# Transposes in 64-row tiles behind the product with the values, and two subtractions back to back

**Profile.** One profiled execution on the slowest core, in us unless ns is written; L12 is line 12 of the kernel. 1 busy time (PEld: TensorE's weight loads), 2 busy tenths in 40 slices (PEclk: granted clock), 3 DMA queues, 4 the chain that ended last, 5 costly groups with the idle time before them and its releaser, 6 DMA issues.

```text
span 399.7 us, 12550 instructions
## 1 busy us (share of the span) xinstructions
PE 376.0 (94%) x3730; PEld 336.9 (84%) x3730; DVE 344.8 (86%) x1138; ACT 219.9 (55%) x658; POOL 227.4 (57%) x339
## 2 busy tenths in 40 slices
PE   1777989999999999999999999999999999999995
PEld 1555878889989988889989988889988999999984
DVE  2887899999999999999999999999999999896751
ACT  2554566555565666555556666555556566655430
POOL 2513266666555566666555566666555566555552
PEclk9997999999999999999999999999999999999998
DMA  7712101111111111111111111111111111001000
GB/s 182 172 41 41 24 10 35 33 36 36 36 20 23 36 36 33 33 36 36 36 23 27 29 36 34 34 34 36 36 32 24 23 21 22 19 18 21 14 13 29
DMA packets 54869, 14.59 MB, mean 37 GB/s; under 512 B 44962, under 2 KB 54850, under 8 KB 54850
## 3 DMA queue, kind: packets, MB, share of 16 engines
q1 hardware_dynamic: 52130, 13.65, 15.8%
q10 hardware_dynamic: 2720, 0.71, 0.8%
HBM read 10.14 MB, written 4.19 MB: 36 GB/s over the span
## 4 chain that ended last, share of the span: by engine, by line
PE 87%; DVE 5%; issue 2%; SPq 2%; POOL 1%; DMA 1%; ACT 1%; POOLq 0%; DVEq 0%
PE U L388 12%; PE U L390 11%; PE U L389 11%; PE B L504 7%; PE B L365 7%; PE A L406 6%; PE A L405 6%; PE A L404 6%; PE B L397 5%; PE A L353 5%; PE A L374 4%; PE A L336 2%; PE A L477 2%; PE U L494 2%; DMA GU_raw<-in_L_ffn_gate_up_proj 1%
## 5 line engine op out<-in xcount | busy, mean ns | idle before, releaser
L388 PE MATMUL U<-WU_hi,X_hi 128*128 128x384 f32 (+1 forms) x256 | 96.3, 376 | 1.1 <-DVE X_lo L771 0.9
L389 PE MATMUL U<-WU_lo,X_hi 128*128 128x384 f32 (+1 forms) x256 | 87.4, 342 | 0.0
L390 PE MATMUL U<-WU_hi,X_lo 128*128 128x384 f32 (+1 forms) x256 | 87.4, 341 | 0.0
L830 POOL TENSOR_TENSOR GW<-GT,WG 128x384 f32<-128x384 f32 x64 | 52.9, 827 | 52.6 <-DVE WG L763 52.6
L550 ACT ACTIVATE GT<-U 128x192 f32<-128x192 f32 x128 | 42.8, 335 | 65.1 <-PE U L390 63.7
L796 POOL TENSOR_TENSOR rs<-ag,half 128x1 f32<-128x1 f32 x64 | 35.1, 549 | 62.8 <-DVE ag L618 62.8
L834 POOL TENSOR_TENSOR AW<-AU,GW 128x384 f32<-128x384 f32 x64 | 64.3, 1004 | 6.2
L543 ACT ACTIVATE PT<-B 128x512 f32<-128x512 f32 x64 | 38.9, 608 | 31.6 <-PE B L365 31.6
L406 PE MATMUL A<-DN_hi,AT_lo 128*128 128x256 f32 x192 | 54.4, 283 | 0.0
L404 PE MATMUL A<-DN_hi,AT_hi 128*128 128x256 f32 x192 | 54.4, 283 | 0.0
L405 PE MATMUL A<-DN_lo,AT_hi 128*128 128x256 f32 x192 | 54.3, 283 | 0.0
(11 more groups left out here) (81 smaller groups left out, 850.4 us busy)
## 6 DMA issues: line engine op xcount, KB each, us to landing
out<-X SPq DMA_DIRECT2D x32, 128.0 KB, 1.7
X<-in_x SPq DMA_DIRECT2D x28, 128.0 KB, 2.1
VB<-in_ctx SPq DMA_DIRECT2D x128, 16.0 KB, 2.1
GU_raw<-in_L_ffn_gate_up_proj SPq DMA_DIRECT2D x8, 192.0 KB, 4.6
CTX<-in_ctx SPq DMA_DIRECT2D x28, 32.0 KB, 1.8
DN_raw<-in_L_ffn_down_proj SPq DMA_DIRECT2D x8, 96.0 KB, 2.9
X<-in_x ACTq DMA_DIRECT2D x1, 256.0 KB, 2.9
WC_raw<-in_L_xattn_Wc ACTq DMA_DIRECT2D x4, 64.0 KB, 4.4
```

What stands on the lines that cost most here:

```text
L388: pe.matmul(o, X2_hi[:, k, :], WU_hi[:, k, cols], start=(k == 0), stop=False)
L389: pe.matmul(o, X2_hi[:, k, :], WU_lo[:, k, cols], start=False, stop=False)
L390: m = pe.matmul(o, X2_lo[:, k, :], WU_hi[:, k, cols], start=False, stop=(k == KC - 1))
L830: pool.tensor_tensor(GW[:, cols].rearrange("p (g i) -> p g i", i=I), GT[:, cols].rearrange("p (g i) -> p g i", i=I), WG[:, n * h:(n + 1) * ...
```

**Old kernel.**

| | before |
|---|---|
| median of 3 runs | 400.97 us (399.67 to 402.11) |
| profiled execution, its time | 401.46 us |
| its span | 399.7 us |
| TensorE busy, whole span | 376.0 us (94%) |
| VectorE busy, whole span | 344.8 us (86%) |
| ScalarE busy, whole span | 219.9 us (55%) |
| GpSimd busy, whole span | 227.4 us (57%) |
| TensorE busy from 100 to 200 us | 100.00 us |
| VectorE busy from 100 to 200 us | 93.04 us |

**Computes.**

```python
x = x + xattn(layernorm(x), ctx, ctx, Wc, bc)
x = x + ffn(layernorm(x), gate_weight, gate_up_proj, down_proj, merge_groups, dominant_experts)

# xattn: b=64, s=64, 4 groups x 4 heads, head size 16
scores = einsum('bghsd,bgtd->bghst', qh, kh) * scale
probs  = softmax(scores)
out    = einsum('bghst,bgtd->bghsd', probs, vh)
return out.reshape(b, s, 256) @ Wc.T + bc

# ffn: top 8 of 32 experts, their weights summed into 8 groups
act = silu(gate) * up                      # gate, up: x @ gate_up_proj[dominant].T
y   = einsum('tgi,ghi->tgh', act, down_proj[dominant])
out = einsum('tg,tgh->th', w_tg, y)
```

**Patch.** Each 128-row transpose of the queries (two), the keys (one) and the spread reciprocals (two) becomes two transposes of 64 rows each, whose results go to two banks of `A`: banks 1 and 3 for queries and keys, banks 0 and 2 for the reciprocals. All of them now stand behind the product with the values, the reciprocals first, with the waits gathered ahead of that product. ScalarE's copies read from the two banks. VectorE does the second score subtraction right behind the first, ahead of the first gated product. The down projection waits for the copy of the reciprocals.

```diff
--- before.py
+++ after.py
@@ -329,18 +329,23 @@
 
         @block.tensor
         def _(pe):
-            def q_both(p):
-
-                pe.wait_ge(xn1_ready, p + 1)
-                for hp in range(2):
-                    mm = pe.transpose(A[:, 1, hp * P:(hp + 1) * P], xn1[:, hp, :, :].rearrange("p g c -> p (g c)"),
-                                      ident[:, :])
-                mm.then_inc(q_t, 1)
-
-            def k_both(p):
-                pe.wait_ge(cs_ready, p + 1)
-                pe.transpose(A[:, 1, 2 * P:3 * P], CS[:, :, :, :].rearrange("p g a d -> p (g a d)"),
-                             ident[:, :]).then_inc(k_t, 1)
+            def row_tiles(out_of, src_of, n):
+
+                for j in range(n):
+                    for i in range(2):
+                        rows = slice(S * i, S * i + S)
+                        m = pe.transpose(out_of(i, j), src_of(rows, j), ident[rows, rows])
+                return m
+
+            def queries_t():
+                row_tiles(lambda i, j: A[:, 1 + 2 * i, j * S:(j + 1) * S],
+                          lambda rows, j: xn1[rows, j, :, :].rearrange("p g c -> p (g c)"), 2).then_inc(q_t, 1)
+                row_tiles(lambda i, j: A[:, 1 + 2 * i, 2 * S:3 * S],
+                          lambda rows, j: CS[rows, :, :, :].rearrange("p g a d -> p (g a d)"), 1).then_inc(k_t, 1)
+
+            def recs_t():
+                row_tiles(lambda i, j: A[:, 2 * i, D + j * S:D + (j + 1) * S],
+                          lambda rows, j: RB[rows, j, :, :].rearrange("p h d -> p (h d)"), 2).then_inc(r_t, 1)
 
             def score_tiles(p):
 
@@ -464,24 +469,23 @@
                         pe.wait_ge(pt_ready, 2 * v + 2)
                     inner_t(d, 1)
                 if s is not None:
-                    pe.wait_ge(sub_ready, 2 * s + 1)
-                if v is not None:
-                    values(v)
-                prepare(prep[1])
+                    pe.wait_ge(sub_ready, 2 * s + 2)
                 if nxt is not None:
-                    q_both(nxt)
-                    k_both(nxt)
+                    pe.wait_ge(xn1_ready, nxt + 1)
+                    pe.wait_ge(cs_ready, nxt + 1)
                 if v is not None:
                     pe.wait_ge(rb_ready, v + 1)
-                    for hp in range(2):
-                        mm = pe.transpose(A[:, 0, D + hp * P:D + (hp + 1) * P], RB[:, hp, :, :].rearrange("p h d -> p (h d)"), ident[:, :])
-                    mm.then_inc(r_t, 1)
+                    values(v)
+                    recs_t()
+                if nxt is not None:
+                    queries_t()
+                prepare(prep[1])
                 if u is not None:
                     up_piece(u, 2)
                     up_piece(u, 3)
                 if d is not None:
-                    if s is not None:
-                        pe.wait_ge(sub_ready, 2 * s + 2)
+                    if v is not None:
+                        pe.wait_ge(rt_ready, v + 1)
                     down_half(d, 0)
                     down_half(d, 1)
                 if m is not None:
@@ -507,8 +511,9 @@
                 prepare(prep[2])
 
             pe.wait_ge(ident_ready, 1)
-            q_both(0)
-            k_both(0)
+            pe.wait_ge(xn1_ready, 1)
+            pe.wait_ge(cs_ready, 1)
+            queries_t()
             schedule(pe, step)
 
 
@@ -525,13 +530,13 @@
 
             def q_evac(p):
                 act.wait_ge(k_t, p + 1)
-                act.activation(QT[:, :, :, :].rearrange("p hp b t -> p (hp b t)"), A[:, 1, 0:D], ACT.Copy).then_inc(qt_ready, 1)
+                act.activation(QT[:, :, :, :].rearrange("p hp b t -> p b hp t"),
+                               A[:, 1:4:2, 0:2 * S].rearrange("p b (hp t) -> p b hp t", hp=2), ACT.Copy).then_inc(qt_ready, 1)
 
             def k_evac(p):
 
                 for a in range(2):
-                    m = act.activation(KT[:, a, :, :].rearrange("p b k -> p (b k)"), A[:, 1, D:D + P], ACT.Copy,
-                                       scale=own[:, a:a + 1])
+                    m = act.activation(KT[:, a, :, :], A[:, 1:4:2, 2 * S:3 * S], ACT.Copy, scale=own[:, a:a + 1])
                 m.then_inc(kt_ready, 1)
 
             def exps(p, b):
@@ -586,7 +591,9 @@
                     k_evac(nxt)
                 if v is not None:
                     act.wait_ge(r_t, v + 1)
-                    act.activation(RT[:, :], A[:, 0, D:2 * D], ACT.Copy).then_inc(rt_ready, 1)
+                    act.activation(RT[:, :].rearrange("p (hp b t) -> p b hp t", hp=2, b=2),
+                                   A[:, 0:3:2, D:D + 2 * S].rearrange("p b (hp t) -> p b hp t", hp=2),
+                                   ACT.Copy).then_inc(rt_ready, 1)
                 if u is not None:
                     act.wait_ge(ntop_ready, u + 1)
                     act.activation(EX[:, :], LG[:, :], ACT.Exp, bias=ntop[:, 0:1]).then_inc(ex_ready, 1)
@@ -695,11 +702,10 @@
                 if s is not None:
                     score_sub(s, 0)
                 prepare(prep[0])
+                if s is not None:
+                    score_sub(s, 1)
                 if u is not None:
                     gated(u, 0)
-                if s is not None:
-                    score_sub(s, 1)
-                if u is not None:
                     alone(dve)
                     dve.wait_ge(lg_ready, u + 1)
                     dve.max(top8[:, :], LG[:, :]).then_inc(top_ready, 1)
```

More of the change, by code:

```diff
@@ L697, in step @@
                 prepare(prep[0])
-                if u is not None:
-                    gated(u, 0)
                 if s is not None:
@@ L702, in step @@
                 if u is not None:
+                    gated(u, 0)
                     alone(dve)
```

**Effect.** The edit cost 0.56% of the run time.

The changed kernel is slower: 404.12 us (median of 20 runs, 402.32 to 404.42) against 401.73 us for the kernel before in the same session (20 runs, 399.67 to 402.26). The ratio is 1.0056, 95% interval 1.0044 to 1.0068.

What follows compares the result with a forecast made beforehand. TensorE's issue, busy 100.00 of 100 us in the steady state, was taken to set the end. Saving 0.27 us a step, 32 times, gave 8.6 us; with a little off for new waits, 393 us, range 387 to 401.

Steps and rivals of the forecast that it cites:

- the sum: Transposes behind the product with the values: about 0.27 us saved a step, 32 times, 8.6 us, a little off for waits.
- TensorE's own issue sets the end: Steady state: TensorE busy 100.00 of 100 us in a step of about 11.2 us, VectorE next at 93%.
- Five transposes from 0.70 to 0.43 us a step: Behind the values: paired 64-row tiles share the array, five pairs 0.28 us, plus 0.15 us kept.
- That this is 0.27 us on the path, 8.6 us in all: TensorE's steady step: the transposes' saving of about 0.27 us shortens the path setting the end, 32 times.
- the 0.15 us that the first full transposes carry: Behind the values: extra time on the first two of five full transposes, kept in the 0.43 us forecast.
- The new waits look harmless: Values and down projection: awaited work ended earlier, 200.99 against 201.24 and 203.50 against 204.63 us; a little taken off.
- A slower end if each tile costs a full transpose, 414 us: Tiles don't overlap: ten times 0.11 us, 0.4 us more a step; chance of slower by over 0.5%: 0.14.

Runs made afterwards that it cites:

- the first four experiments: Against the changed kernel: old order in first five steps, 400.66 us; preparation alone put back, 403.26; full transposes in new order, 406.17; idle TensorE kept busy, 399.82.

**Why the prediction was wrong.**

The main cause: the loss is made in the first steps, where the pipeline fills, and not in the steady state. In the second step the product with the values waits for the second score subtraction, which there has two weight subtractions of 0.75 us ahead of it. TensorE's preparation of the down weights now comes behind the transposes, and ScalarE's copy and VectorE's subtraction of these weights stand ahead of the work for which the output projection waits. In the profiled runs TensorE stands idle longer (1.72 us instead of 0.73 ahead of the values), its granted clock falls to half earlier (about 27 us instead of 35), and the step from the second to the third scores takes 12.40 us instead of 9.44. With the old order in the first five steps alone, the tiles kept, the kernel took 400.66 us against 401.28 for the kernel before: the loss was gone. That is why the change is slower. Why it gained nothing on the other side, where the sum had 8.6 us, is that of 0.24 us a step saved by the tiles some 0.23 were given back next to them.

- **TensorE's own issue sets the end.** Right in the steady state (100.00 of 100 us busy before and after), but the sum stretched it over all 32 steps. The first steps were not looked at; there TensorE stood idle in between and was at half clock from about 35 to 42 us before the change already.
- **Five transposes from 0.70 to 0.43 us a step.** This was nearly met: the ten tiles take 0.46 us, 46 ns each, and a full transpose repeats every 0.11 us, so they do run side by side. The saving was 0.24 us where the transposes stand.
- **That this is 0.27 us on the path, 8.6 us in all.** Here the sum failed. It kept the 0.15 us that the first full transposes carry behind the product with the values, and put the change back from the row tiles to the full array at nothing. The next full-array matmul took 0.37 us in place of 0.18, and with full transposes in the same order 0.18 again; the values started 0.04 us later behind the work ahead of them. What is left is 0.02 us a step (11.207 to 11.190), 0.35 us over 21 steps. The Trainium skill, "TensorEngine Tiling (Array Packing)", Key Properties, says that a switch of the tiling mode drains TensorE; the 0.19 us behind the tiles agree with it.
- **The new waits look harmless.** The values' new wait for the second subtraction, and the down projection's for the copy of the reciprocals, were taken to cost nothing. This is the step that turned the sign. It was read from one steady step, and there it held: the copy of the reciprocals ended at 206.20 us, the down projection started at 207.27. In the fill it did not hold, because VectorE's and ScalarE's lists have the weights' preparation between the same operations, and the sum had no term for the preparation that TensorE itself now does later. With the values' wait alone put back in the first five steps the kernel took 401.96 us (0.95 us over the kernel before beside it, not 2.39), with the preparation alone put back 403.26 us (1.98 over); only both together gave all of it back.
- **A slower end if each tile costs a full transpose, 414 us.** This was the one way named to a slower end, and it is not how the slower end came about: ten tiles took 0.46 us, 46 ns each. The Trainium skill, "TensorE: Matmul & The Clock Gate", section "LDWEIGHTS (loading the stationary operand)", prices a weight load by its columns; by its formula 128 columns are 107 ns, an estimate of 1.07 us for ten one after another, more than twice the measured time; here the measurement decides.

The clock's share was measured by itself. With idle TensorE kept busy by spare matmuls and no wait taken away, the changed kernel took 399.82 us in place of 404.12 (0.9954 of the kernel before in place of 1.0056), and from the output projection to the next scores 1.93 us in place of 3.71. A like filling took the kernel before to 398.58 us. In the profiled executions the delay at the sixth scores fell from 2.82 to 1.33 us, so about half of it is clock and half is waiting. Runs at one mean granted clock, 0.996, say the same of the waiting: 399.92 to 400.21 us for the changed kernel with the spare matmuls (six runs), 398.54 to 398.83 for the kernel before with them (four). The kernel before, with nothing added, shows how the time goes with the clock: of its 29 runs beside the first four experiments, the three with a mean granted clock of 0.996 took 398.35 to 399.58 us, and the twelve with 0.983 took 401.42 to 402.50. The split is less sure than the cause: by all runs the filled kernels lie 0.97 us apart (each beside its own runs of the kernel before) or 1.24 (by the medians as they are), and the mean clock differs from run to run (0.978 to 0.986 in the changed kernel's 20).

**What to carry to other kernels.**

Read a reordering in the prologue's steps too, with the prologue's extra work in the lists of every engine: a wait that is met early in the steady state may be the last to end there. Price the next full-array instruction together with the tiles ahead of it: here it took back 0.19 of the 0.24 us that they saved. And where TensorE waits in a fill, look at its granted clock: here the longer waits cost some 1.3 us by themselves and about as much again through the clock.

**What the hardware showed that was not expected.**

- The first full-array matmul behind the 64-row tiles took 0.37 us instead of 0.18, so five transposes made shorter by 0.24 us gained almost nothing (0.02 us a step).
- Spare matmuls in a fill made both kernels faster, the changed one from 1.0056 of the kernel before to 0.9954, the kernel before to 0.994 of itself.
- The granted clock reads 1.00 from the start of the traces before and after, but until some 24 us the durations are those of half clock: four transposes at 22.55 us took 1.11 us, four like them at full clock 0.66. So the early rows of that column do not show the clock in these traces, and the durations do.
- The new order with full transposes cost 0.05 us in every step (11.257 against 11.207). The gap ahead of the values grew from 0.47 to 0.54 us; why is open.
